# Cross-attention and expert layer: fp32 scores from unsplit keys and queries, inputs in batch slices, first loads issued together

**Profiler page.** How to read it: one execution, slowest core, us unless ns; L and a number is a source line. 1 busy time by engine, 2 the same in 40 slices (tenths; PEclk the granted TensorE clock), 3 DMA queues, 4 the chain that set the end, 5 groups by cost and what they waited for, 6 DMA issues and landing times.

```text
span 1872.2 us, 30405 instructions
## 1 busy us (share of the span) xinstructions
PE 1764.0 (94%) x11428; PEld 1556.8 (83%) x11428; DVE 912.9 (49%) x1477; ACT 785.0 (42%) x2043; POOL 441.9 (24%) x486
## 2 busy tenths in 40 slices
PE   5799899899896999999999999999999999999996
PEld 4577677677674889999999999999999999999995
DVE  4665765866764433222224545445454545444441
ACT  3555655655654311111113444444444444444431
POOL 2433533543433004000001111212221112212110
PEclk9899999999998999999999999999999999999998
DMA  5123323322323524222124555555554555555521
GB/s 182 36 62 116 106 65 113 111 81 93 120 84 126 177 74 71 68 68 66 57 79 153 168 152 153 156 159 151 155 151 148 147 157 155 150 154 154 156 40 17
DMA packets 97374, 216.84 MB, mean 116 GB/s; under 512 B 10420, under 2 KB 34072, under 8 KB 97276
## 3 DMA queue, kind: packets, MB, share of 16 engines
q1 hardware_dynamic: 81500, 177.11, 29.6%
q0 software_dynamic: 15776, 38.40, 9.1%
HBM read 170.06 MB, written 45.40 MB: 115 GB/s over the span
## 4 chain that ended last, share of the span: by engine, by line
PE 66%; DVE 1%; ACT 1%; POOL 0%; issue 0%; ACTq 0%
PE psG L80 7%; PE psG L82 7%; PE psG L81 7%; PE psU L80 7%; PE psU L82 7%; PE psU L81 7%; PE psY L80 7%; PE psY L81 7%; PE psY L82 7%; PE psY L1157 1%; DVE h_lo L87 0%; POOL out L1094 0%; DVE hg L1321 0%; ACT h_hi L1195 0%; ACT hg L1219 0%
## 5 line engine op out<-in xcount | busy, mean ns | idle before, releaser
L1219 ACT ACTIVATE hg<-psG 128x384 f32<-128x384 f32 (+1 forms) x192 | 95.3, 496 | 615.9 <-PE psU L82 615.9
L1321 DVE TENSOR_TENSOR hg<-psU,hg 128x384 f32<-128x384 f32 (+1 forms) x192 | 108.1, 563 | 470.4 <-ACT hg L1219 470.4
L80 PE MATMUL psY<-dn_hi,h_hi 128*128 128x512 f32 x584 | 229.5, 393 | 2.1 <-DVE h_lo L87 2.1
L82 PE MATMUL psY<-dn_hi,h_lo 128*128 128x512 f32 x584 | 230.7, 395 | 0.0
L81 PE MATMUL psY<-dn_lo,h_hi 128*128 128x512 f32 x584 | 230.2, 394 | 0.0
L459 ACT ACTIVATE probs<-probs,peak 100x100 f32<-100x100 f32 x512 | 186.1, 367 | 64.2 <-DVE peak L623 64.2
L87 DVE TENSOR_TENSOR gu_lo<-gu_raw,gu_hi 128x1024 fp32r<-128x1024 f32 x135 | 165.5, 1226 | 45.2 <-ACT gu_hi L1195 45.2
L1080 POOL DMA_INDIRECT xg<-after_attention_normed,idx_gather x48 | 48.4, 1009 | 549.9 <-PE psY L1157 535.5
L87 DVE TENSOR_TENSOR h_lo<-hg,h_hi 128x384 fp32r<-128x384 f32 (+1 forms) x192 | 108.3, 564 | 122.0 <-ACT h_hi L1195 122.0
L367 POOL TENSOR_TENSOR probs<-probs,total 100x800 f32<-100x800 f32 x64 | 97.6, 1525 | 292.7 <-DVE total L628 292.7
L1195 ACT ACTIVATE h_hi<-hg 128x384 fp32r<-128x384 f32 (+1 forms) x192 | 101.6, 529 | 128.3 <-DVE hg L1321 128.3
(11 more groups left out here) (163 smaller groups left out, 4114.0 us busy)
## 6 DMA issues: line engine op xcount, KB each, us to landing
gu_raw<-in_wgu SPq DMA_DIRECT2D x135, 512.0 KB, 4.3
dn_raw<-in_wdn SPq DMA_DIRECT2D x136, 256.0 KB, 3.2
craw<-in_ctxT SPq DMA_DIRECT2D x8, 800.0 KB, 6.5
craw<-in_xT SPq DMA_DIRECT2D x8, 800.0 KB, 7.2
xin<-in_x SPq DMA_DIRECT2D x32, 200.0 KB
xres<-in_x SPq DMA_DIRECT2D x32, 200.0 KB
after_attention<-x SPq DMA_DIRECT2D x32, 200.0 KB
after_attention_normed<-xn SPq DMA_DIRECT2D x32, 200.0 KB
```

The costliest lines, as they stand in the source:

```text
L80: nc.tensor.matmul(out, lhs.hi[li], rhs.hi[ri], start=first, stop=False)
L82: return nc.tensor.matmul(out, lhs.lo[li], rhs.hi[ri], start=False, stop=last)
L1219: nc.scalar.activation(hg[:, f % 2, 0:n], G[f % 2][:, 0:n], ACT.Gelu).then_inc(gelu_done, 1)
L1321: nc.vector.tensor_tensor(hg[:, f % 2, 0:n], U[f % 2][:, 0:n], hg[:, f % 2, 0:n], ALU.mult)\
```

**Timings so far.**

| | before |
|---|---|
| time, median of 3 runs | 1873.48 us (1868.55 to 1875.37) |
| profiled execution: its own time, its span | 1873.7 us, 1872.2 us |
| TensorE busy | 1764.0 us (94%) |
| VectorE busy | 912.9 us (49%) |
| ScalarE busy | 785.0 us (42%) |
| GpSimd busy | 441.9 us (24%) |
| 0 to 600 us (attention): TensorE / VectorE / ScalarE / GpSimd busy | 514.7 / 386.0 / 327.1 / 240.3 us |
| granted TensorE clock, 0 to 600 us | 0.96 of full |

**Reference program.**

```python
def xattn(Q, K, V, WQ, WK, WV, Wfc, bfc):          # Q = layernorm(x), K = V = ctx_1024
    q = (Q @ WQ.T).reshape(B, Sq, NHEAD, D_K).transpose(0, 2, 1, 3)
    k = (K @ WK.T).reshape(B, Skv, NHEAD, D_K).transpose(0, 2, 1, 3)
    v = (V @ WV.T).reshape(B, Skv, NHEAD, D_K).transpose(0, 2, 1, 3)
    scores = jnp.einsum('bhqd,bhkd->bhqk', q, k) / jnp.sqrt(jnp.float32(D_K))
    scores = jnp.where(causal, scores, -jnp.inf)
    attn = jax.nn.softmax(scores, axis=-1)
    y = jnp.einsum('bhqk,bhkd->bhqd', attn, v).transpose(0, 2, 1, 3).reshape(B, Sq, D_MODEL)
    return y @ Wfc.T + bfc
x = x + xattn(layernorm(x), ctx_1024, ctx_1024, ...)
x = x + ffn(layernorm(x), ...)                     # top-k routing, 16 experts, one shared
```

**Change tried.** Keys and queries are kept whole in fp32 (`qT`, `kT`, each twice), written by one ScalarE copy per chunk; the two VectorE subtractions of their low halves are gone, and the scores are one fp32 matmul for each head in the place of three fp32r ones. Inputs arrive as slices of one batch, each split when its turn comes; the low halves of the context are all made by GpSimd from the second group on. The first loads are issued together into buffers that are free at the start, and the first two key chunks are multiplied in the order high by high, low by high, high by low, each as soon as its halves exist. The orders of VectorE, ScalarE and GpSimd within a step are changed too. The eight projection chunks stay in the fourth step.

```diff
-        cT = Halves(ctx, nc, "cT", [P, KC, GT])
-        qT = Halves(ctx, nc, "qT", [P, KC, GT])
-        kT = Halves(ctx, nc, "kT", [P, KC, GT])
+        cT = [Halves(ctx, nc, f"cT{i}", [P, KC, GT]) for i in range(2)]
+        qT = [sb(f"qT{i}", [P, KC, GT]) for i in range(2)]
+        kT = [sb(f"kT{i}", [P, KC, GT]) for i in range(2)]
...
+        def chunks_of(n):
+            g, b = divmod(n, GB)
+            if g >= NG - 1:
+                return ()
+            return tuple(range(2 * KC)) if b == GB - 1 else ()
...   # sync: first loads
-            load_ctx(0)
-            load_w(0)
-            load_w(1)
+            load_w("k", 0)
+            sp.dma_start(craw[:, :, :], ...ctxT...[:, :, 0:GT]).then_inc(craw_in, 16)
+            load_w("k", 1)
             sp.dma_start(xin[:, :, :], t.w["q"]...).then_inc(wq_in, 16)
-            sp.wait_ge(ctx_lo, GB)
-            load_xraw(0)
-            load_w(2)
+            sp.dma_start(x0raw[:, :, :], ...xT...[:, :, 0:GT]).then_inc(x0raw_in, 16)
+            load_w("v", 0)
+            load_w("v", 1)
+            load_w("o", 0)
...   # scalar
-            def kq_hi(i, use):
-                act.wait_ge(B_full, use)
-                copy((kT if i < KC else qT).hi[:, i % KC, :], Bk[i % 2][:, 0:GT]).then_inc(kq_act, 1)
+            def kq_copy(g, i):
+                act.wait_ge(B_full, full("kq", g, i))
+                copy((kT if i < KC else qT)[g % 2][:, i % KC, :], bank("kq", g, i)[:, 0:GT]).then_inc(kq_done, 1)
...   # vector
-            def kq_lo(i, done):
-                side = kT if i < KC else qT
-                dve.wait_ge(kq_act, done)
-                low_part(nc.vector, side.lo[:, i % KC, :], Bk[i % 2][:, 0:GT], side.hi[:, i % KC, :]).then_inc(B_dve, 1)
...   # vector: order of a step, before (b < 3), cut to the calls
-   masks(0)  invert(n-1, 1)  p_copies(0, 1)  masks(1)  peaks(0)  p_copies(2, 3)  residual(n-2)
-   x2T_split(n-3)  attended(n-1)  peaks(1)  invert(n, 0)  bn_stats/bn_aggr(n-2)  ln1(n+4)
+   masks(0)  invert(n-1, 1)  p_copy(0) p_copy(1)  masks(1)  peaks(0)  peaks(1)  residual(n-2)  ln2(n-2)
+   p_copy(2) p_copy(3)  ln1(n+4)  x2T_low(n-3)  invert(n, 0)  low part of yT (n-1)
...   # scalar: order of a step, before (b < 3), cut to the calls
-   x_split  scale_x2(n-3)  exponentials(0)  x2T_split(n-3)  yT.hi(n-1)  exponentials(1)
-   v_split(n+1)  exponentials(2)  exponentials(3)
+   ctx_high, x_high  scale_x2(n-3)  exponentials(0)  exponentials(1)  x2T_high(n-3)
+   exponentials(2)  yT.hi(n-1)  exponentials(3)  v_copy(n+1)
...   # gpsimd: order of a step
-   x_split  bias(n-2)  normalise(n, 0)  rstd(n-2)  normalise(n, 1)
+   add_bias(n-2)  normalise(n-1, 1)  ctx_low, x_low  rstd2(n-2)  normalise(n, 0)
...   # tensor
-                for i, (left, right) in enumerate(((qT.hi, kT.hi), (qT.hi, kT.lo), (qT.lo, kT.hi))):
-                    for j in range(HC):
-                        q = slice(DK * j, DK * (j + 1))
-                        last = nc.tensor.matmul(A[0:SQ, j, c * SQ:(c + 1) * SQ], left[q, c, tokens], right[q, c, tokens],
-                                                start=i == 0, stop=i == 2, tile_position=(DK * j, 0))
+                    for j in range(HC):
+                        q = slice(DK * j, DK * (j + 1))
+                        last = nc.tensor.matmul(A[0:SQ, j, c * SQ:(c + 1) * SQ], qT[g % 2][q, c, tokens(m)],
+                                                kT[g % 2][q, c, tokens(m)], start=True, stop=True,
+                                                tile_position=(DK * j, 0))
```

More of the change, by code:

```diff
@@ L216, in kq_count, with bank, full @@
+        order = [("kq", 0, i) for i in range(2 * KC)]
+        for n in range(B + 3):
+            kq_now = [("kq", n // GB + 1, i) for i in chunks_of(n)]
+            turns = [("p", n - 1, c) for c in range(KC)] if has(n - 1) else []
+            order += turns[0:2] + kq_now[0:1] + turns[2:4] + kq_now[1:]
+        place = {use: k for k, use in enumerate(order)}
+        def bank(*use):
+            return Bk[place[use] % 2]
+        def full(*use):
+            return place[use] + 1
         def kq_count(g, i):
@@ L225, in attended_rows, with raw, raw_sem, raw_count @@
+        def raw(m, kind):
+            i = m % 2 + (2 if kind == "x" else 0)
+            return craw[:, :, i * SQ:(i + 1) * SQ]
+        def raw_sem(m, kind):
+            return slice_in[m % 2 + (2 if kind == "x" else 0)]
+        def raw_count(m):
+            return 16 * ((m - GB) // 2 + 1)
+        def tokens(m):
+            return slice(m % GB * SQ, (m % GB + 1) * SQ)
         def attended_rows():
             return A[:, 0, 0:KC * SQ].rearrange("p (c q) -> p c q", c=KC)
[L229 to L235, removed]
@@ L279, in _, with step @@
             sp.dma_start(gate_raw[:, :, :], t.gateT.rearrange("(k p) n -> p k n", p=P)).then_inc(gate_in, 16)
[L280 to L295, removed]
+            for m in (GB, GB + 1):
+                load_slice(m, "c")
+                load_slice(m, "x")
+            sp.wait_ge(wq_lo, 1)
+            for m in range(GB):
+                load_x(m)
+            load_x(GB)
+            def step(n):
+                g, b = divmod(n, GB)
                 if has(n - 3):
@@ L313, in step @@
                         sp.dma_start(dst[:, :, :].bitcast(f32), src[:, :, 0:N0]).then_inc(handover.tokens_in, 16)
-            groups(sp, step)
+                if b == 2 and has(n - 6):
+                    store_turned(g - 1)
+            for n in range(B + 3):
+                step(n)
             for i in range(2):
@@ L322, in _, with ctx_lo0, x_lo0, ctx_low @@
         def _(pool):
[L323 to L327, removed]
+            def ctx_lo0(m):
+                pool.wait_ge(ctx_hi, m + 1)
+                low_part(nc.gpsimd, cT[0].lo[:, :, tokens(m)], craw[:, :, tokens(m)], cT[0].hi[:, :, tokens(m)])\
+                    .then_inc(ctx_lo, 1)
+            def x_lo0(m):
+                pool.wait_ge(xT_hi, m + 1)
+                low_part(nc.gpsimd, xT.lo[:, :, tokens(m)], x0raw[:, :, tokens(m)], xT.hi[:, :, tokens(m)])\
+                    .then_inc(xT_lo, 1)
+            def ctx_low(m):
+                pool.wait_ge(ctx_hi, m + 1)
+                side = cT[m // GB % 2]
+                low_part(nc.gpsimd, side.lo[:, :, tokens(m)], raw(m, "c"), side.hi[:, :, tokens(m)]).then_inc(ctx_lo, 1)
+            def x_low(m):
+                pool.wait_ge(xT_hi, m + 1)
+                low_part(nc.gpsimd, xT.lo[:, :, tokens(m)], raw(m, "x"), xT.hi[:, :, tokens(m)]).then_inc(xT_lo, 1)
             def rstd1(g):
@@ L352, in ctx_split @@
[L352 to L360, removed]
-            rstd1(0)
[L363 to L368, removed]
@@ L397, in _, with rstd2 @@
-            groups(pool, step)
+            def rstd2(m):
+                i = m % 2
+                mean, var, off = mv2[:, i, 0:1], mv2[:, i, 1:2], offset2[:, i, :]
+                pool.wait_ge(ln2_mv, m + 1)
+                pool.tensor_scalar(var, var, EPS, None, ALU.add).then_inc(ln2_eps, 1)
+                pool.wait_ge(ln2_eps, m + 1)
+                pool.tensor_tensor(var, var, half[:, 0:1], ALU.pow).then_inc(ln2_rstd, 1)
+                pool.tensor_scalar(off, mean, -1.0, None, ALU.mult).then_inc(ln2_minus, 1)
+                pool.wait_ge(ln2_rstd, m + 1)
+                pool.wait_ge(ln2_minus, m + 1)
+                pool.tensor_tensor(off, off, var, ALU.mult).then_inc(ln2_offset, 1)
@@ new lines, in _ @@
+            pool.memset(ident[:, :], 0.0).then_inc(setup, 1)
+            pool.memset(half[:, :], -0.5).then_inc(setup, 1)
+            pool.wait_ge(setup, 2)
+            pool.affine_select(out=ident[:, :], in_=ident[:, :], compare_op=ALU.not_equal, fill=1.0,
+                               base=0, pattern=[[-1, P]], channel_multiplier=1).then_inc(setup, 1)
+            for m in (0, 1):
+                ctx_lo0(m)
+            for m in range(GB):
+                x_lo0(m)
+            rstd1(0)
@@ new lines, in step @@
+            def step(n):
+                early, late = ctx_steps(n)
+                if has(n - 2):
+                    add_bias(n - 2)
+                if has(n - 1):
+                    normalise(n - 1, 1)
+                for m in early:
+                    ctx_low(m)
+                for m in x_steps(n):
+                    x_low(m)
+                for m in late:
+                    ctx_low(m)
+                if has(n - 2):
+                    rstd2(n - 2)
+                if has(n) and n % GB == GB - 1 and n < B - 1:
+                    rstd1(n // GB + 1)
+                if has(n):
+                    normalise(n, 0)
@@ new lines, in x_high @@
+            def x_high(m):
+                act.wait_ge(raw_sem(m, "x"), raw_count(m))
+                act.wait_ge(B_full, full("kq", m // GB - 1, 2 * KC - 1))
+                copy(xT.hi[:, :, tokens(m)], raw(m, "x")).then_inc(xT_hi, 1)
+            w_split("k", 0)
+            act.wait_ge(craw_in, 16)
+            for m in range(GB):
```

(307 more changed lines are left out.)

498 lines of the change are left out of this document (181 added, 317 removed).

**Forecast.** TensorE was taken to bound the expert layer and most of the attention, with only the attention changing. Short steps 5, long steps 8 and start 5 sum to about 18 us less: 1856 us, range 1835 to 1880.

**After the run.** The kernel now needs 1.1% more time.

The kernel after takes 1891.84 us (median of 4 runs, 1891.1 to 1893.24) against 1871.95 us for the kernel before, measured beside it: a ratio of 1.0107, 95% interval 1.0086 to 1.0128. It is slower by about 1.1%.

A forecast was written before the change was run, and what follows sets the result against it.

The forecast's parts named there:

- The short steps: Attention steps of 12.3 us: 1.3 us of wait removed, 0.3 us of scores, 1.6 given back; 24 steps gain about 5 us.
- some 1.6 us given back: Short step: second maxima, residual and statistics ahead of the last probability copies cost this, partly because the residual already delayed values.
- The scores: Attention scores, one fp32 matmul per head: about 0.9 us a batch, 0.3 less, about 10 us over 32, if row tiles overlap.
- The way named for a slower result: Scores: fp32 row tiles do not overlap, about 2.7 us a batch, 48 us more, about 1905 us; slower overall 0.16.
- The long steps: Seven attention steps: subtractions leave VectorE, 13.4 us of first-chunk waits mostly shrink; gain about 8 us with the scores.
- The start: Kernel start: first product begins near 8 us, not 11.3, and the 4.3 us split-input wait goes; about 5 us gained.

**Why the prediction was wrong.**

The forecast was 1856 us, faster by about 18 us; the kernel came out at 1891.8, slower by 20 us against the kernel before, measured beside it.

**The main cause.** In the short steps (those without projection chunks) the new order of VectorE does the second maxima, the residual and the layer statistics ahead of the last two copies of transposed probabilities. TensorE's next attend matmuls (probabilities by values) need those copies, and all that TensorE has behind them waits too: 65.0 us in 24 waits, against 8.0 us in 21 before. With the four items put back in the old order, and nothing else, the kernel takes 1834.3 us instead of 1891.8. The same new order put alone into the kernel before takes 1955.4 us instead of 1873. With the order undone the loss is gone, and the order alone makes one. Which of the items moved ahead of the copies counts most was not tried.

**The short steps: this step of the prediction failed.** It took off 1.3 us of VectorE's wait and 0.3 us of scores, and put "some 1.6 us given back" against them for the items that now stand ahead of the last copies: a gain of 0 to 0.5 us a step, about 5 us in all. The two savings came: VectorE's wait for the exponentials, 1.26 us in one short step of the kernel before read line by line, is gone in one of the kernel after, and the scores take 0.3 us less. The term given back was too small. The prediction had its parts right (second maxima 1.1, residual 0.7 and statistics 0.8 us), but these make 2.6 us and not 1.6; in that step of the kernel after the last copies start 2.74 us behind the start of the second maxima. The missing 1 us was written off partly against a wait of the values for the residual, and that wait was only 0.65 us in the step read. In the mean of 18 short steps the last copies end 1.53 us later behind the start of the scores (9.35 against 7.82 us), and the way from there to the values got 0.48 us shorter (0.46 against 0.94 us): 1.05 us lost, where the forecast had a gain.

**The term that was not in the sum at all** is the clock of TensorE behind the new wait. The 12 matmuls that make the next batch's values, up to the start of the next scores, take 4.45 us in the mean of the 18 steps instead of 3.33 us, +1.12 us. In the step read, behind a wait of 3.08 us, they run 0.43 us apart, at 1.2 GHz, until they return to 0.23 us, at 2.4 GHz. The Trainium skill, in "TensorE: Matmul & The Clock Gate", section "Wait — 56ns, not 53.3ns?", gives 426.7 ns cold and 215.7 ns warm for back-to-back matmuls of 512 columns; the trace agrees for the first and shows somewhat more, 0.23 us, for the second. Slow values came in 4 of the 18 steps before and in all 18 after. So a short step grew by 2.2 us (14.3 against 12.1), about half of it by the late copies and half by the clock, and the 22 short steps cost 49.3 us, where 5 us of gain were forecast. With the values product moved into the gap, and VectorE's late copies left as they are, the kernel takes 1852.5 us; in its trace the waits at these places are at most 1.5 us, the values' first group is back from 526 to 424 ns, slow values come in one of the 18 steps, and the granted clock of 132 to 570 us goes from 0.92 to 0.99. How the 39.3 us gained there divide between wait and clock was not separated by a run.

**The scores: right.** Forecast 0.3 us less a batch if fp32 row tiles (heads on separate groups of 32 rows of TensorE) overlap; 1.27 us became 0.96. The way named for a slower result, row tiles that do not overlap and 2.7 us a batch, did not come about: a slower result came, but by another way. The sum of that rival was also off: 48 us more and 8 us less than 1873 us is 1913 us, not 1905, and no row shows its 2.7 us.

**The long steps: right in direction, too small.** Forecast about 8 us for seven; they gave 23.9: six went from 32.8 to 30.0 us and the first from 34.9 to 27.4. The wait of the first chunk for copied probabilities, 13.4 us in seven, is gone, as are the smaller ones for low halves. Whether the removed subtractions, the whole keys and queries or the new orders took it away was not tried apart.

**The start: right in mechanism, mostly given back.** Forecast about 5 us; 1.9 us came. The first product starts 2.1 us sooner (9.2 against 11.3 us, where "near 8" was said) and the first scores 10.8 us sooner (39.0 against 49.8), but the third scores only 1.9 us: GpSimd's first division of probabilities stands behind a context slice whose load ends at about 52 us. With that slice split one step later, the third scores start 3.6 us sooner (one run); a wait of 8.0 us is left, about 2 us of it behind two further slices.

**The end: not in the sum.** From the last scores to the expert layer the kernel after takes 5.5 us less (39.9 against 45.4 us); what gave it was not tried.

**What the rest of the change was worth.** With the order mended the kernel is 2.0% faster than before (0.9797, 0.978 to 0.9814): 38.6 us, more than the forecast's 18 us, hidden under a loss of 57.5 us.

**What to carry to other kernels.**

When a change reorders one engine's program, take one step of the trace and write down, for each item that another engine waits for, what now stands in front of it; then add all of it up, and do not set it off against slack that has been measured smaller. An engine that works in order passes such a delay on to whoever waits: in the Trainium skill's words ("PSUM — Partial Sum Buffer", section "Engine vs sequencer instructions") the queues of ScalarE, VectorE and GpSimdE "are strict FIFO", and this case's trace shows copies that could have begun at the last transposes starting 3.4 us behind them. A gap of TensorE costs more than its length if the clock falls behind it (here 1.12 us in the mean short step), so look at the mean length of the matmuls behind a wait and at the granted clock, and if the late item can't be moved, put independent matmuls in front of what needs it.

**What the runs showed of the hardware.**

- The clock: with a wait of up to 3.1 us in each short step, matmuls of 512 columns behind it ran 0.43 us apart and the granted clock of 132 to 570 us was 0.92; with the same work and waits of at most 1.5 us at these places it was 0.98 and 0.99. Busy time of TensorE went up (1764.0 to 1768.2 us) with 512 fewer matmul records, and down (1730.5 us) when only their order changed.
- The clock also fell without a long wait: in 4 of 18 short steps of the kernel before, behind waits of 0.5 to 0.7 us with groups of small matmuls (100 columns) between them, and in one of 18 with the values product moved forward, behind a wait of 1.5 us.
- fp32 matmuls in four row tiles of 32 overlap: 16 of 100 columns take 0.96 us in all (32 records), against 1.27 us for 48 fp32r ones of the same shape. By the 0.23 us that 512 columns take in the values product, 100 columns take about 45 ns, and 32 such records one behind the other would take about 1.4 us (an estimate from these rows). One fp32 product thus cost less than the three-part fp32r one at this size.
